# A routing table held eight times in DRAM, fewer and wider reads of it, and a different interleave of projections and scalings

### What does this kernel compute?

```python
def layer(x):                      # x: 32 x 16 x 16 x 64, float32
    x = x + conv_gate(ln_c(x))     # covariance pooling, Newton steps, two 3x3 convs, sigmoid gate
    t = tokens(x)                  # 32 x 256 x 64
    return t + ffn(ln_t(t))

def ffn(x, gate_w, gate_b, w1, w2, w3):        # 16 experts, 64 -> 128 -> 64
    probs = softmax(x @ gate_w + gate_b)
    top_probs, top_idx = top_k(probs, 2)
    top_probs = top_probs / sum(top_probs)
    dispatch = sum(one_hot(top_idx, 16) * top_probs[..., None], axis=-2)   # token x expert
    h1 = einsum('bsd,edh->bseh', x, w1)
    h2 = einsum('bsd,edh->bseh', x, w2)
    expert_out = einsum('bseh,eho->bseo', silu(h1) * h2, w3)
    return einsum('bseo,bse->bso', expert_out, dispatch)
```

### What was edited?

The table in DRAM is laid out by half (even experts, odd experts) and held eight times for either half; two DMAs, one for either half, write it. A read is now one DMA for all 128 partitions, eight partitions from each copy. The second pair's parts become steps 0, 1, 2, 3 one by one and then 4 to 7 together. All reads of the first table, the plain part (steps 0 to 2) included, are issued ahead of those of the second. POOL weighs and adds the plain steps right after scaling step 7, and adds them into `acc` ahead of scaling steps 14 and 15. PE alternates two `expand` with two `project`, where it did four and four. `g_buf` has six buffers in place of eight.

```diff
+COPIES = 8
-G_BUFS = 8
+G_BUFS = 6
-DISPATCH_PARTS = (tuple(slice(k, k + 1) for k in range(PLAIN, EP)) + (slice(0, PLAIN),), (slice(0, 1), slice(1, 2), slice(2, 4), slice(4, EP)))
+DISPATCH_PARTS = (tuple(slice(k, k + 1) for k in range(PLAIN, EP)) + (slice(0, PLAIN),), tuple(slice(k, k + 1) for k in range(4)) + (slice(4, EP),))
...
-    dispatch = nc.dram_tensor("dispatch", (PAIRS, E, J, P), F32, kind="Internal").ap()
-    dispatch_v = dispatch.rearrange("n (k two) j p -> two n k (j p)", two=2)
+    dispatch = nc.dram_tensor("dispatch", (PAIRS, 2, COPIES, EP * J, P), F32, kind="Internal").ap()
+    dispatch_v = dispatch.rearrange("n two copy kj p -> n (two copy) (kj p)")
...
-        dtok = sb("dtok", [P, PAIRS, E, J])
+        dtok = sb("dtok", [P, PAIRS, 2, EP, J])
...
             def read_table(q, parts):
-                sp.wait_ge(dispatch_out[q], 16)
+                sp.wait_ge(dispatch_out[q], 2 * 16)
                 for i in parts:
                     own = DISPATCH_PARTS[q][i]
-                    for two in range(2):
-                        sp.dma_start(disp[halves[two], q, own, :], dispatch_v[two, q, own, :].partition_broadcast(HALF)).then_inc(disp_in[q][i], 16)
-            read_table(0, range(EP - PLAIN))
-            read_table(1, (0, 1, 2))
-            read_table(0, (EP - PLAIN,))
-            read_table(1, (3,))
+                    width = (own.stop - own.start) * TOK
+                    rows = dispatch_v[q, :, own.start * TOK:own.stop * TOK].unsqueeze(1).broadcast_to([2 * COPIES, HALF // COPIES, width])
+                    sp.dma_start(disp[:, q, own, :].rearrange("p k t -> p (k t)"), rows).then_inc(disp_in[q][i], 16)
+            for q in range(PAIRS):
+                read_table(q, range(len(DISPATCH_PARTS[q])))
...
             weights(1)
             for n in range(5, EP):
                 scale(n)
-            for n in range(EP, 12):
-                scale(n)
             weigh(0)
             weigh(1)
             add(1)
-            scale(12)
-            scale(13)
             weigh(2)
             add(2)
-            scale(14)
-            scale(15)
+            for n in range(EP, 14):
+                scale(n)
             pool.wait_ge(acc_kept, 1)
             pool.wait_ge(summed, PLAIN - 1)
             nc.gpsimd.tensor_tensor(acc[:, 0, :], acc[:, 0, :], y_buf[:, 0, :], ALU.add).then_inc(summed, 1)
+            scale(14)
+            scale(15)
...
-                act.dma_start(dispatch[q].rearrange("e j p -> (e j) p"), dT[:, q, :]).then_inc(dispatch_out[q], 16)
+                for two in range(2):
+                    rows = dT[two * EP * J:(two + 1) * EP * J, q, :]
+                    act.dma_start(dispatch[q, two].rearrange("copy kj p -> kj copy p"), rows.unsqueeze(1).broadcast_to([EP * J, COPIES, P])).then_inc(dispatch_out[q], 16)
...
-                if n == 11:        # ACT: acc_psum[0] to acc
+                if n == 9:
...
-                if n == 15:        # DVE: finish_first(0), finish_first(1)
+                if n == 13:
...
             expand(5)
-            expand(6)
-            expand(7)
-            for n in range(3, 7):
+            project(3)
+            project(4)
+            for n in range(6, STEPS, 2):
+                expand(n)
+                expand(n + 1)
+                project(n - 1)
                 project(n)
-            for n in range(EP, STEPS, 4):
-                for m in range(n, n + 4):
-                    expand(m)
-                for m in range(n - 1, n + 3):
-                    project(m)
                 if n == 12:
                     untranspose()
             project(STEPS - 1)
```

More of the change, by code:

```diff
@@ L322, in weights @@
                 pool.wait_ge(first_weighed, 2 * (c + 1))
-                nc.gpsimd.tensor_tensor(dtok[:, c].rearrange("p e j -> p j e"), first[:, c, 0], first[:, c, 1], ALU.add).then_inc(dispatch_made, 1)
+                nc.gpsimd.tensor_tensor(dtok[:, c].rearrange("p two k j -> p j k two"), first[:, c, 0].rearrange("p j (k two) -> p j k two", two=2),
+                                        first[:, c, 1].rearrange("p j (k two) -> p j k two", two=2), ALU.add).then_inc(dispatch_made, 1)
             def arrive(q, k):
@@ L327, in arrive @@
                     if k == own.start:
-                        pool.wait_ge(arrived, 2 * 16)
+                        pool.wait_ge(arrived, 16)
             def scale(n):
@@ L802, in transpose_dispatch @@
                 pe.wait_ge(logits_kept, q + 1)
-                nc.tensor.transpose(dispatch_psum, dtok[:, q, :, :].rearrange("p e j -> p (e j)"), ident[:]).then_inc(dispatch_T, 1)
+                nc.tensor.transpose(dispatch_psum, dtok[:, q].rearrange("p two k j -> p (two k j)"), ident[:]).then_inc(dispatch_T, 1)
             def expand(n):
```

### What did one profiled run look like?

How to read it: one execution, slowest core, us unless ns; L and a number is a source line. 1 busy time by engine, 2 the same in 40 slices (tenths; PEclk the granted TensorE clock), 3 DMA queues, 4 the chain that set the end, 5 groups by cost and what they waited for, 6 DMA issues and landing times.

```text
span 82.6 us, 1291 instructions; the slowest of 8 cores (80.2 to 82.6 us)
## 1 busy us (share of the span) xinstructions
PE 70.3 (85%) x378; PEld 36.5 (44%) x378; DVE 45.7 (55%) x176; ACT 31.3 (38%) x82; POOL 33.1 (40%) x58
## 2 busy tenths in 40 slices
PE   0009999978499999999999999999999994999960
PEld 0004666867376334365424543354622661723240
DVE  4578654542986978359962873066470066362330
ACT  6006532334031334654735670076441255260030
POOL 6156000202140260025898018209696999900000
PEclk9999999999999999999999999999999999999999
DMA  0413995900000000286600278999970000000012
GB/s 26 100 29 66 199 197 98 222 12 8 0 0 0 0 0 16 73 205 197 164 8 16 70 143 100 213 250 236 223 158 11 0 0 0 8 0 0 0 64 64
DMA packets 8359, 6.56 MB, mean 79 GB/s; under 512 B 3488, under 2 KB 6304, under 8 KB 8352
## 3 DMA queue, kind: packets, MB, share of 16 engines
q1 hardware_dynamic: 8192, 6.41, 35.8%
q10 hardware_dynamic: 160, 0.07, 0.3%
HBM read 6.14 MB, written 0.33 MB: 78 GB/s over the span
## 4 chain that ended last, share of the span: by engine, by line
PE 81%; DVE 6%; DMA 4%; ACT 3%; issue 2%; SPq 0%; DVEq 0%; ACTq 0%
PE bank L811 21%; PE bank L819 15%; PE bank L843 14%; PE bank L693 8%; DMA xs<-in_x 4%; PE bank L816 4%; PE bank L830 4%; PE bank L797 2%; PE bank L720 2%; PE bank L708 2%; PE bank L699 1%; PE bank L857 1%; PE bank L715 1%; PE bank L711 1%; PE bank L726 1%
## 5 line engine op out<-in xcount | busy, mean ns | idle before, releaser
L652 DVE TENSOR_TENSOR g_buf<-s_buf,bank 128x512 f32<-128x512 f32 x32 | 21.6, 687 | 20.0 <-ACT s_buf L444 18.1
L811 PE MATMUL bank<-xst,w_in 64*128 64x512 f32 x64 | 30.2, 640 | 0.0
L444 ACT ACTIVATE s_buf<-bank 128x512 f32<-128x512 f32 x32 | 18.7, 596 | 22.1 <-PE bank L811 22.0
L340 POOL TENSOR_TENSOR xd<-xst,disp 128x512 f32<-128x512 f32 x13 | 16.4, 1277 | 15.7 <-DMA disp<-dispatch 15.7
L819 PE MATMUL bank<-xd,w_in 64*128 64x512 f32 x52 | 20.4, 609 | 1.1 <-DVE g_buf L652 1.1
L811 PEld LDWEIGHTS bank<-xst,w_in 64*128 64x128 f32 x64 | 11.8, 201 | 9.7 <-issue 7.5
L843 PE MATMUL bank<-g_buf,w 128*64 128x512 f32 x52 | 12.0, 600 | 0.0
L819 PEld LDWEIGHTS bank<-xd,w_in 64*128 64x128 f32 x52 | 7.9, 185 | 6.0 <-issue 4.3
L816 PE MATMUL bank<-xst,w_in 64*128 64x512 f32 x12 | 8.3, 826 | 0.0
L708 PE MATMUL bank<-ident,xn 128*128 128x128 f32 x4 | 1.8, 463 | 6.1 <-DVE xn L549 6.1
L843 PEld LDWEIGHTS bank<-g_buf,w 128*64 128x64 f32 x52 | 3.4, 136 | 7.6 <-issue 4.7
(11 more groups left out here) (111 smaller groups left out, 82.5 us busy)
## 6 DMA issues: line engine op xcount, KB each, us to landing
disp<-dispatch SPq DMA_DIRECT2D x14, 128.0 KB, 3.9
w_in<-in_L_ffn_w SPq DMA_DIRECT2D x4, 256.0 KB, 7.2
disp<-dispatch SPq DMA_DIRECT2D x2, 512.0 KB, 12.0
disp<-dispatch SPq DMA_DIRECT2D x2, 384.0 KB, 8.9
w<-in_L_ffn_w SPq DMA_DIRECT2D x1, 512.0 KB, 5.0
disp<-dispatch SPq DMA_DIRECT2D x2, 256.0 KB, 6.9
xs<-in_x SPq DMA_DIRECT2D x2, 128.0 KB, 2.9
out<-o_buf SPq DMA_DIRECT2D x1, 128.0 KB, 1.8
```

What stands on the lines that cost most here:

```text
L340: nc.gpsimd.tensor_tensor(xd[:, m % XD_BUFS, :], xst[:, q, :], disp[:, q, k, :], ALU.mult).then_inc(xd_made, 1)
L444: nc.scalar.activation(s_buf[:, done % S_BUFS, :], ps_h1[done % TRIPLE][:, :], ACT.Silu).then_inc(silu_done, 1)
L652: nc.vector.tensor_tensor(g_buf[:, n % G_BUFS, e, :], s_buf[:, done % S_BUFS, :], ps_h2[done % TRIPLE][:, :], ALU.mult).then_inc(hidden_ma ...
L811: nc.tensor.matmul(ps_h1[done % TRIPLE][:, :], w_in[halves[1 - e], k, e, :], xst[halves[1 - e], q, :], start=True, stop=True).then_inc(h1_ ...
```

### How fast was the old version?

| what | us |
|---|---|
| time before, median of 3 (range) | 83.74 (83.57 to 84.11) |
| the profiled execution: its own time | 84.36 |
| the profiled execution: span of the slowest core (core 3), of the fastest (core 0) | 82.6, 80.2 |
| PE busy over the span | 70.3 (85%) |
| DVE, POOL, ACT busy | 45.7, 33.1, 31.3 |
| POOL's `xd` (L340) idle, waiting for the DMA of `disp` | 15.7 in 6 waits, longest 6.1 |
| DVE's `g_buf` (L652) waiting for ACT; ACT's `s_buf` (L444) waiting for PE | 18.1; 22.0 |
| write `dispatch<-dT` (x2, 32 KB each), issue to landing | 1.8 |
| read `disp<-dispatch` of 128 KB (x14), issue to landing | 3.9 |
| SyncE issuing the first ten reads of `disp`, the second ten | 32.40 to 38.48; 44.97 to 51.62 |

### Faster or slower?

Slower: a run takes 1.1% more time than it did.

| | before | after |
|---|---|---|
| median, us (range, 9 runs each) | 83.74 (83.53 to 84.51) | 85.38 (84.41 to 88.49) |
| ratio, 95% interval | | 1.011 (1.0066 to 1.0155) |
| span by core in the profiled execution, us | 80.2 to 82.6 | 80.8 to 84.6 |

The ratio leaves disturbed runs out and the median does not, so the two differ. The change made the kernel 1.1% slower, about 0.9 us, where 1.9 us less was forecast. The profiled execution after took 86.39 us.

A forecast was written before the change was run, and what follows sets the result against it. From about 26 us on PE was taken to set the end. The terms -3.1 + 0.3 + 0.75 + 0.1 = -1.95 us gave 81.8 us, range 80.7 to 83.2.

The forecast's parts named there:

- The stalls that should go: PE's blocks of steps 8 to 11 and 12 to 15: 3.1 us of stall from late scaled tokens would be taken off.
- The failed step: Second pair's start: POOL scales step 8 at about 51.6, done at 52.9 just when PE comes; 0.3 us lost.
- the switches: PE's alternation: three more switches between expand and project at about 0.25 us each, adding 0.75 us.
- The five weighing operations: POOL's weighing, about 1.28 us each, 6.4 us, would move into the time POOL waited for the second table.
- The write's own size: First table's eightfold write: about 0.7 us later at PE, mostly made up by the next parts, 0.1 us left.
- The named danger: Eightfold write lands 3 us later, PE waits at steps 3 and 8: 84.8 us; slower by over 1% had chance 0.08.

### Why was the prediction wrong?

The forecast was 1.9 us less; the kernel became 1.1% slower. The main cause of that slowdown is the eightfold write of the table: with the new order and the old, single table the kernel took 0.998 of the time before, with the new table 1.011, and with the eightfold write but each part still read by two DMAs of 64 partitions from one copy 1.051. The new table costs about 1.1 us where 0.1 was forecast. The larger part of the miss has another cause: the new order, forecast to save 2.05 us, saved about 0.2 with the old table.

- **The stalls that should go did go.** It was said that 3.1 us of waits of PE, at steps 10 and 14, would vanish since POOL weighs the plain part earlier and stays ahead afterwards. They did: from step 10 on, two steps with their projections run in 5.50 us on every core, apart from the transposes of the first sum.
- **The failed step: step 8 would be ready just when PE comes to it, with 0.3 lost.** Step 8 is the first of the second pair. It cost 2.4 us on the slowest core with the new order and the old table (PE's block of steps 8 and 9 took 6.06 us, an undisturbed one 3.64; median over the cores 1.7 lost) and 4.1 us on the slowest core of the changed kernel (7.74, with the clock at half for a part of it; 0 to 1.7 on the others). With 3.1 saved, 2.4 lost here and 1.0 for the switches the new order comes out at about nothing, as measured. The five weighing operations were counted from the moment POOL was free, 45.2, but their data, 768 KB read behind the first table, landed at 46.6 and 46.9 on the slowest cores of the two kernels. With steps 8 and 9 scaled ahead of three of the five the ratio went from 0.998 to 0.9885, and the loss in their block to 0.8 us or less on every core: this weighing ate part of the gain. Another 0.6 to 1.3 us was then lost one block later on seven cores, where the weighing that was put off held step 10.
- **A term that was missing: the second table's write queues behind the plain part's reads.** The second write was taken to be as quick as before. From its issue to the first read of the second table it took 1.80 to 1.86 us before; with the plain part's reads issued ahead it took 3.7 to 5.1 us at an unchanged 32 KB (2.9 on one core of sixteen in two runs). At 256 KB it took 2.6 us with no reads in flight, and in the changed kernel 3.5 to 5.1 on five cores and 2.6 on three. The Trainium skill (DMA: Bandwidth & Descriptors, Issuing engines are not separate DMA queues) says that DMAs started by different engines run on the same 16 DMA engines and interleave; by that a write from ACT shares them with SyncE's reads, and the traces agree: with the old table in the new order the write landed 0.1 to 1.4 us after those reads on every core.
- **The write's own size was right, what follows it was not.** The first table was put about 0.7 us later, of which 0.6 would be made up. The write landed 0.8 later (1.83 to 2.65), but none of what followed was made up: against the old table in the same order the second write was issued 1.95 us later (41.93 and 43.88, medians of the cores). The first part was scaled at 35.9 before and 37.9 after (medians of the cores), 1.95 us later: the reads behind the large write took 5.2 us in place of 4.0. In the new order two reads of 64 partitions took 4.8 behind the same large write and 3.7 behind a small one, so the write brings it. Why reads are slow behind it was not found.
- **Nothing stood in the sum for the clock.** Cores that waited 1.38 to 1.82 us at step 3 then ran at half the clock (granted 0.50) for about 3 us; those that waited 0.46 to 0.83 did not. Two cores whose tokens came 0.26 us apart were 1.96 us apart at the next write. The time is the slowest core's, so a fall on one of eight is enough. It is not the whole loss: two runs whose slowest core kept its full clock took 84.4 us, still 0.7 above the kernel before.
- **The switches** between `expand` and `project` were put at 0.75 us for three more and measured 1.0, by the 0.34 us that a round takes beyond its matmuls. A smaller miss of the same sign.
- **The named danger was the right place, and its number is partly luck.** It was said that a write landing 3 us later would hold step 3 and step 8 and give 84.8; that is close to 1.011 times 83.74, 84.7. But that sum counts the 3 us once, where two waits would give 87.8. The write landed 0.8 us later at step 3 and up to 3.3 at step 8, the latter at 32 KB as well; the weighing, the slower reads and the clock made up the rest.

### What carries over to other kernels?

When a transfer is moved ahead of another in the issue order, ask which later write or read will find the DMA engines taken, even if it is small and issued by another engine: 32 KB took about 4 us in place of 1.8 here. Work moved into a wait fits only if its own data is there when the wait begins, and what the wait was for must still come first when it lands. Where PE is nearly always busy, a stall of over a microsecond can cost twice, by itself and by the clock, so a change should be judged by its longest single wait on any core, and not by the sum of waits alone.

### What did the runs show of the hardware that was not expected?

- One DMA over 128 partitions whose source begins with a dimension of 2 ran on two of the 16 DMA engines (busy share 0.13, 52 GB/s) and took the kernel to 141.3 us; with 16 source rows outermost the same reads took part in a flow of 319 GB/s in a stretch of 2 us (core 3).
- Reads issued after a 256 KB write had landed by its semaphore were slower to bring their first part than after a 32 KB write: 4.8 and 3.7 us in the median of the eight cores, with the same form of reads. Why stays open.
- The granted clock went to half after a single wait of PE: after all of 1.38 us and more that the changed kernel showed, and once after one of 1.31 us, while with the old table in the new order waits of 1.31 and 1.34 us left it full. The length of the wait alone does not settle it.
